# Splitting the first loads over three DMA queues, and the second group's patch products in another PSUM bank

**Trace summary.** How to read it: one execution, slowest core, us unless ns; L and a number is a source line. 1 busy time by engine, 2 the same in 40 slices (tenths; PEclk the granted TensorE clock), 3 DMA queues, 4 the chain that set the end, 5 groups by cost and what they waited for, 6 DMA issues and landing times.

```text
span 283.3 us, 5987 instructions
## 1 busy us (share of the span) xinstructions
PE 234.6 (83%) x1489; PEld 192.6 (68%) x1490; DVE 193.0 (68%) x698; ACT 154.6 (55%) x438; POOL 110.7 (39%) x121
## 2 busy tenths in 40 slices
PE   0579799999999999798989949999999999994000
PEld 0557688879888979476666637888888888883000
DVE  1531989788887879877669875666656666663194
ACT  0334458666666658657534313666666656665162
POOL 0300000073635445272755000666666566566000
PEclk9997999999999999979999997999999999999555
DMA  6989914060716010010110212323223233210796
GB/s 206 339 276 355 344 57 171 2 207 21 227 29 209 20 41 28 28 41 19 47 41 30 57 47 58 85 79 89 82 76 88 84 84 86 79 37 22 205 292 175
DMA packets 31413, 31.61 MB, mean 112 GB/s; under 512 B 4322, under 2 KB 27275, under 8 KB 30496
## 3 DMA queue, kind: packets, MB, share of 16 engines
q1 hardware_dynamic: 25128, 23.55, 27.9%
q0 software_dynamic: 3392, 6.36, 6.7%
q10 hardware_dynamic: 2872, 1.45, 1.9%
HBM read 22.82 MB, written 9.03 MB: 112 GB/s over the span
## 4 chain that ended last, share of the span: by engine, by line
PE 74%; DVE 10%; ACT 4%; issue 4%; DMA 3%; ACTq 2%; SPq 1%; POOLq 0%; POOL 0%; DVEq 0%
PE bank L1448 15%; PE bank L1186 13%; PE bank L1468 9%; PE bank L1201 6%; PE bank L1457 4%; PE bank L1269 3%; PE bank L1382 2%; PE bank L1439 2%; DMA xd<-y_dram 2%; DVE sh_h L1003 2%; PE bank L1369 2%; PE bank L1200 2%; PE bank L1370 2%; PE bank L1273 2%; PE bank L1232 2%
## 5 line engine op out<-in xcount | busy, mean ns | idle before, releaser
L730 POOL DMA_INDIRECT xs_dram<-xd,pos_i x50 | 52.4, 1047 | 86.1 <-DVE pos_i L915 73.3
L746 POOL DMA_INDIRECT y_dram<-att,goal x56 | 55.0, 983 | 52.3 <-ACT att L675 29.2
L1186 PE MATMUL bank<-wt,xp_both 128*128 128x128 f32 x288 | 38.9, 291 | 0.0
L656 ACT ACTIVATE att<-bank 128x256 f32<-128x256 f32 x56 | 21.5, 383 | 31.3 <-PE bank L1448 31.3
L1186 PEld LDWEIGHTS bank<-wt,xp_both 128*128 128x128 f32 x288 | 37.6, 205 | 1.2 <-issue 0.4
L1121 DVE CAST xsT_h<-bank 128x128 fp32r<-128x128 f32 x56 | 16.3, 292 | 29.6 <-PE bank L1439 29.6
L1468 PE MATMUL bank<-w_sb,att 128*128 x224 | 34.9, 279 | 0.0
L1468 PEld LDWEIGHTS bank<-w_sb,att 128*128 128x128 f32 x224 | 29.4, 192 | 0.6 <-issue 0.2
L1448 PE MATMUL bank<-xp_both,xsT_h 128*128 x56 | 27.3, 488 | 0.9 <-DVE xsT_l L1124 0.4
L1140 DVE TENSOR_TENSOR att<-att,bank 128x256 f32<-128x256 f32 x56 | 23.0, 411 | 1.8 <-ACT att L656 1.8
L1448 PE MATMUL bank<-xp_both,xsT_l 128*128 x56 | 22.6, 403 | 0.0
(11 more groups left out here) (199 smaller groups left out, 491.0 us busy)
## 6 DMA issues: line engine op xcount, KB each, us to landing
xp_both<-in_patches SPq DMA_DIRECT2D x7, 1152.0 KB, 5.0
xs<-xs_dram SPq DMA_DIRECT2D x56, 64.5 KB, 1.8
xd<-y_dram SPq DMA_DIRECT2D x8, 384.0 KB, 6.3
w<-in_w SPq DMA_DIRECT2D x2, 1024.0 KB, 8.3
y_dram<-att,goal POOLq DMA_INDIRECT x56, 2.3
xs_dram<-xd,pos_i POOLq DMA_INDIRECT x50
hrow<-in_txt SPq DMA_DIRECT2D x2, 384.0 KB, 10.1
wt<-in_w_tok SPq DMA_DIRECT2D x2, 320.0 KB, 5.9
```

What stands on the lines that cost most here:

```text
L656: A(hs[q][:], bank[2 + q][:, 0:HID], ACT.Silu).then_inc(silu_done[at], 1)
L730: nc.gpsimd.indirect_dma_start(out=xs_dram[:, :], out_offset=bass.IndirectOffsetOnAxis(ap=pos_i[0:rows, j, k:k + 1], axis=0), in_=xd[0:row ...
L746: nc.gpsimd.indirect_dma_start(out=y_dram[:, :], out_offset=bass.IndirectOffsetOnAxis(ap=goal[u][:, 0:1].bitcast(I32), axis=0), in_=ys[u][ ...
L1186: M(bank[7][:, 0:D], xp[p][:, k, :], wt[:, k, :], start=(k == 0), stop=False)
```

**Old kernel.**

| what | value |
|---|---|
| time, median of 3 (lowest, highest) | 285.09 us (284.8, 287.1) |
| profiled execution: its own time, its span | 285.14 us, 283.3 us |
| PE, DVE, ACT, POOL busy | 234.6, 193.0, 154.6, 110.7 us |
| mean granted clock of TensorE | 0.942 |
| ScalarE ends its last load issue, its table load runs | 7.41 us, 7.44 to 8.72 us |
| constants (`cst`): issued, then time to landing | 1.64 us, 7.2 us |
| first group's products begin and end | 10.46 us, 18.24 us |

**Task.**

```python
def reference(x, txt, tok_W, tok_b, cls, pos, Wqk, bqk, lepe_w, lepe_b, gate_w, gate_b, w1, w3, w2, sw1, sw3, sw2):
    patches = ...                                   # [16, 64, 2352]
    tokens = einsum("bpi,hi->bph", patches, tok_W) + tok_b
    h = concatenate([concatenate([cls, tokens], 1) * pos, txt], 1)     # [16, 193, 128]
    x = layernorm(h)
    q, k = split(elu(x @ Wqk + bqk) + 1)            # 8 heads of 16
    z = 1 / (q . mean(k) + 1e-6)
    kv = rope(k)^T x / 193
    h = h + rope(q) kv * z + depthwise_conv3(x, lepe_w) + lepe_b
    t = layernorm(h)
    shared = (silu(t @ sw1) * (t @ sw3)) @ sw2
    idx = top2(t @ gate_w.T + gate_b);  p = sigmoid(top2 values of t @ gate_w.T), normed to a sum of 1
    return h + shared + sum over the two experts e of p_e * ((silu(t @ w1[e]) * (t @ w3[e])) @ w2[e])
```

**Patch.** The four pieces of the first-layer weights are issued by ScalarE instead of SyncE; SyncE issues the patches alone. Six small loads (`bq_in`, `posb`, the first group's text, `cols`, `gateb_sb`, `dest_sb`) go from ScalarE to GpSimd, behind its memsets. The constants are issued behind the second piece of the weights, `wqk_sb` behind the fourth. The products of group 1 go to bank 3, so they no longer wait for VectorE to have read those of group 0; all four parts of them move ahead, two of them ahead of the first group's projections, one ahead of its transposes. The transposes into bank 3 wait for VectorE's reading instead.

```diff
@@ -338,13 +338,10 @@
 
         @block.sync
         def _(sp):
-            w_of_block = w_tok[0:KB * P, :].rearrange("(q k) h -> q k h", k=KB)
-
             def patches_of(g):
                 return patches[g * IN_D:g * IN_D + KB * P, :].rearrange("(q k) t -> q k t", k=KB)
 
             for i, (a, b) in enumerate(FIRST):
-                sp.dma_start(wt[:, a:b, :], w_of_block[:, a:b, :]).then_inc(first_loaded[i], 16)
                 sp.dma_start(xp[0][:, a:b, :], patches_of(0)[:, a:b, :]).then_inc(first_loaded[i], 16)
             sp.dma_start(wt_rest[:], w_tok[KB * P:IN_D + 1, :]).then_inc(s_wtok, 16)
             sp.wait_ge(ones_set, 2)
@@ -417,14 +414,12 @@
             A = nc.scalar.activation
             act.dma_start(cls_in[:, 0, :], cls[:, :].broadcast_to([B, D])).then_inc(s_cls, 16)
             act.dma_start(cls_in[:, 1, :], pos[0:1, :].broadcast_to([B, D])).then_inc(s_cls, 16)
-            act.dma_start(cst[:], consts[:, :]).then_inc(s_cst, 16)
+            w_of_block = w_tok[0:KB * P, :].rearrange("(q k) h -> q k h", k=KB)
+            for i, (a, b) in enumerate(FIRST):
+                act.dma_start(wt[:, a:b, :], w_of_block[:, a:b, :]).then_inc(first_loaded[i], 16)
+                if i == 1:
+                    act.dma_start(cst[:], consts[:, :]).then_inc(s_cst, 16)
             act.dma_start(wqk_sb[:], wqk[:, :]).then_inc(s_wqk, 16)
-            act.dma_start(bq_in[:], bqk[:, :].broadcast_to([4, 2 * D])).then_inc(s_bq, 16)
-            act.dma_start(posb[:], pos[1:1 + P, :]).then_inc(s_pos, 16)
-            act.dma_start(hrow[:, 1:3, :], txt[0:2].rearrange("b t d -> t b d")).then_inc(txt_loaded[0], 16)
-            act.dma_start(cols[:], small[:, :]).then_inc(s_cols, 16)
-            act.dma_start(gateb_sb[:], gate_b[:, :].broadcast_to([P, E])).then_inc(s_cols, 16)
-            act.dma_start(dest_sb[:], dests[:, :]).then_inc(s_ids, 16)
             act.preload_act_table_set("natural_log_exp_and_others")
 
             def inverse_log(g):
@@ -703,6 +698,12 @@
             for i in range(2):
                 nc.gpsimd.memset(xr[i][:], 1.0).then_inc(ones_set, 1)
             nc.gpsimd.memset(pad[:], 0.0).then_inc(pad_set, 1)
+            pool.dma_start(bq_in[:], bqk[:, :].broadcast_to([4, 2 * D])).then_inc(s_bq, 16)
+            pool.dma_start(posb[:], pos[1:1 + P, :]).then_inc(s_pos, 16)
+            pool.dma_start(hrow[:, 1:3, :], txt[0:2].rearrange("b t d -> t b d")).then_inc(txt_loaded[0], 16)
+            pool.dma_start(cols[:], small[:, :]).then_inc(s_cols, 16)
+            pool.dma_start(gateb_sb[:], gate_b[:, :].broadcast_to([P, E])).then_inc(s_cols, 16)
+            pool.dma_start(dest_sb[:], dests[:, :]).then_inc(s_ids, 16)
             pool.wait_ge(s_cst, 16)
             for table, at in ((cosx, C_COS), (sinx, C_SIN)):
                 for t in range(3):
@@ -786,7 +787,7 @@
             def patch_rows(g):
 
                 dve.wait_ge(tok_done, g + 1)
-                V.tensor_tensor(hrow[:, 3 * g, :], bank[7][:, 0:D], posb[:], ALU.mult).then_inc(hp_done, 1)
+                V.tensor_tensor(hrow[:, 3 * g, :], bank[3 if g == 1 else 7][:, 0:D], posb[:], ALU.mult).then_inc(hp_done, 1)
 
             def patch_stats(g):
                 dve.wait_ge(hp_done, g + 1)
@@ -1176,18 +1177,19 @@
             def tokens(g, part):
                 p = g % 2
                 first, end = ((0, 5), (5, 10), (10, 15), (15, KB + 1))[part]
+                ps = bank[3 if g == 1 else 7]
                 if first == 0:
-                    after(pe, hp_done, g)
+                    after(pe, hp_done, 0 if g == 1 else g)
                     after(pe, x_loaded[p], 32 * (g // 2 + p))
                 for k in range(first, min(end, KB)):
                     if g == 0 and k in FIRST_AT:
 
                         pe.wait_ge(first_loaded[FIRST_AT[k]], 32)
-                    M(bank[7][:, 0:D], xp[p][:, k, :], wt[:, k, :], start=(k == 0), stop=False)
+                    M(ps[:, 0:D], xp[p][:, k, :], wt[:, k, :], start=(k == 0), stop=False)
                 if end > KB:
                     if g == 0:
                         pe.wait_ge(s_wtok, 32)
-                    M(bank[7][:, 0:D], xr[p][0:KR + 1, :], wt_rest[:], start=False, stop=True).then_inc(tok_done, 1)
+                    M(ps[:, 0:D], xr[p][0:KR + 1, :], wt_rest[:], start=False, stop=True).then_inc(tok_done, 1)
 
             def turn_rows(g):
 
@@ -1247,6 +1249,8 @@
             def turn_turned(g):
 
                 after(pe, h2_done, g)
+                if g == 0:
+                    pe.wait_ge(hp_done, 2)
                 feature_rows(bank[3], rr).then_inc(qrT_done, 1)
 
             def sums(g):
@@ -1326,25 +1330,29 @@
             M(bank[5][:, 0:D], ft_c[0:1, D:2 * D], xcls[0:1, :], start=True, stop=True).then_inc(cls_pe, 1)
 
             pe.wait_ge(small_set, 4)
-            for i in range(G):
-                if i >= 1:
+            tokens(1, 0)
+            turn_rows(0)
+            tokens(1, 1)
+            project_most(0)
+            project_rest(0)
+            tokens(1, 2)
+            tokens(1, 3)
+            for i in range(1, G):
+                if i > 1:
                     tokens(i, 3)
-                    turn_queries(i - 1)
+                turn_queries(i - 1)
                 if i >= 2:
                     turn_second(i - 2)
-                if i >= 1:
-                    sums(i - 1)
-                    turn_turned(i - 1)
+                sums(i - 1)
+                turn_turned(i - 1)
                 if i >= 2:
                     gate(i - 2)
                 turn_rows(i)
-                if i >= 1:
-                    attend(i - 1)
+                attend(i - 1)
                 project_most(i)
                 if i + 1 < G:
                     tokens(i + 1, 0)
-                if i >= 1:
-                    mixed_rows(i - 1)
+                mixed_rows(i - 1)
                 project_rest(i)
                 if i + 1 < G:
                     tokens(i + 1, 1)
```

**Outcome.** The kernel now needs 0.92% more time.

| what | before | after |
|---|---|---|
| median of 15 runs (lowest, highest) | 284.93 us (284.2, 287.1) | 288.4 us (285.89, 292.05) |
| ratio, 95% interval | | 1.0092 [1.0059, 1.0125] |
| profiled execution: its own time, its span | 285.14, 283.3 us | 287.81, 286.0 us |
| mean granted clock of single runs | 0.939 (25 runs beside the experiments) | 0.931 (17 runs) |

The ratios here leave disturbed executions out, so they can be smaller than the quotient of the medians. The kernel became slower by 0.9%, about 2.6 us; 281.9 us was forecast, with a range of 279.6 to 284.6.

A forecast was written before the change was run, and what follows sets the result against it. TensorE was taken as held by loads and short ScalarE and VectorE chains until 35 us, then nearly always busy. Saving 3.4 us (1.2 included) less 0.2 for DMA gave 285.1 less 3.2, 281.9 us, range 279.6 to 284.6.

The forecast's parts named there:

- Eight issues instead of ten let that chain: Kernel start: fewer ScalarE load issues let the chain to TensorE's first transpose, at 10.27 us, start a microsecond or two earlier.
- As long as the constants, now behind two pieces of weights, land no later: Kernel start: condition for the earlier class row chain; the bias that the class projection needs hangs on the constants too.
- the first term: Kernel start: class projection, at 15.09 us before, comes earlier by at most 1.27 us, taken as 1.2.
- a sum of 3.2: Whole kernel: 3.4 us saved in the head, the 1.2 included, with 0.2 us estimated lost to DMA.
- its way to the other side: Head: constants, bias or position rows land 3 to 4 us later, the fill gives back only part: 287 us.
- The idle time filled by group 1's products: TensorE's 1.69 us idle at 18.78 us takes five products; projections end at 23.4 against 26.84 us.
- The 0.85 us of a projected tile: TensorE's head: time counted for each projected tile at full clock, three projections ending at 23.4 us.
- by the same 3.4 us: After the projections: VectorE's ELU and rotation chain keeps its length, so group 1's rows move 3.4 us earlier.
- what is saved in the head should reach the end: From 36 us on TensorE is busy nearly all the time, so savings in the first 35 us carry through.

**Why the prediction was wrong.**

The main cause of the measured outcome, 0.9% slower, is the loading: with the new queues alone and TensorE's order as before the trace was 1.9 us late from the first group's products to the last group's, and the ratio was 1.015 [1.010, 1.020], from three single times. Within that part it is the six small loads on GpSimd's queue. From 2 to 12 us that queue took 20.0% of the DMA engines' time for 0.24 MB, and with the six loads taken off it and all else as changed, the class projection started at 14.93 instead of 16.81 us and the ratio fell from 1.0092 to 1.0015 [0.9984, 1.0047]. In that kernel the loads changed their place along with their queue, and the two effects were not separated. The other part, TensorE's new order, gains in the head and gives it back through the clock: alone it left the time as it was (1.0009 [0.9975, 1.0042]).

Point by point:

- "Eight issues instead of ten let that chain", the class row's, "start a microsecond or two earlier": it did. ScalarE's table load began at 5.21 instead of 7.44 us, and the normed class row was ready at 7.6 instead of 10.1 us. Nothing came of it.
- "As long as the constants, now behind two pieces of weights, land no later": this condition failed, and with it the first term. The constants landed at 11.46 instead of 8.85 us, the query/key weights at 16.7 instead of 9.9 us, and the class projection started 1.72 us later where 1.2 us earlier was forecast. That is an error of 2.9 us in a sum of 3.2. The prediction did name this as its way to the other side, but gave it small weight: slower had a chance of 0.09. That its 287 us for this case came near the measured time is partly luck, since it knew nothing of the clock that took 3.7 us in the trace (below). It looked at how soon the loads are issued, and not at what they compete for: the DMA engines' busy share before was 0.77 from 0 to 10 us and 0.90 from 10 to 20 us, which left little to gain by issuing earlier. The Trainium skill says the same in "DMA: Bandwidth & Descriptors", section "Rules for kernel authors": spreading DMAs over the issuing engines doesn't help bandwidth, since all run on the same 16 DMA engines, and only saves issue time. The traces of these two kernels agree: 306 GB/s before, 298 GB/s after, from 2 to 12 us. With the six loads off GpSimd's queue and the first loads still on two queues it was 339 GB/s in the same stretch, so what stands on the queues did change the rate.
- The idle time filled by group 1's products: right. From group 0's last product to the end of the three projections the kernel before takes 9.1 us (17.75 to 26.84) and the kernel after 6.9 us (19.53 to 26.4), with the clock at 1.00 instead of 0.79 from 20 to 28 us. The forecast counted 2.2 us for it. With the order changed alone, group 1's normed rows were transposed at 31.54 instead of 34.23 us, and 0.5 us of that 2.7 us was already there at group 0's last product, which leaves 2.2 us again. (The 0.85 us of a projected tile is right, but the row given for it shows 0.64; the bias matmul ahead takes the other 0.21.)
- That group 1's rows move "by the same 3.4 us", and that "what is saved in the head should reach the end": this step failed too. The products that were moved ahead had filled TensorE's time until VectorE's rotation ended. Without them TensorE stands still for 1.38 us and then for 1.35 us, 2.9 us apart in start, where the kernel before has 0.20 and 1.36 us and stays at full clock. In the kernel after, 10.2 us at 1.2 GHz followed, from 32.4 us on; from group 1's transposes to group 2's last product it took 12.8 us instead of 9.1, a loss of 3.7 us. Ten matmuls of no use in each pause, added to the changed kernel, kept the clock at 1.00 and brought the ratio to 0.9996 [0.996, 1.0032]. The Trainium skill says, in "TensorE: Matmul & The Clock Gate", section "What's actually happening", that the throttled state is the default and activity releases the throttle; the filled pauses agree with it, with a clock of 1.00 from 28 to 36 us. The prediction had even read a clock of 0.78 around the old idle time in a row, and counted only what would vanish, not what new pauses would bring.
- In the two traces the parts add up: the changed kernel is 1.8 us late at group 0's last product, 0.4 us early at group 1's transposes, where 3.4 us early was forecast, and 3.3 us late from group 2's last product to the last group's. Over all runs they add up less neatly. Each of two repairs alone took back nearly the whole loss (1.0015 with nothing on GpSimd's queue and the pauses open, 0.9996 with the pauses filled and the loads as changed), though each leaves the other part in place. The length at half clock in the head was 10.2 us in the profiled execution of the changed kernel and 3.4 us in each of four variants that leave the pauses open. The times of the changed kernel that count in its ratio go from 285.89 to 290.01 us, with mean clocks from 0.941 down to 0.925.

What stays open: why the half clock lasted 10.2 us in one trace and 3.4 us in four others was not found, nor how often the long one occurs. With the order changed alone, the trace is still 1.6 us ahead at the last group's products, yet the median equals that of the kernel before (ratio 1.0009 [0.9975, 1.0042]). Over all runs the mean clock was 0.930 there against 0.939, which is by an estimate 39.5 us at half clock against 34.6 us, counted as twice the missing share of the clock times the span. Part of that lies behind the groups, where the traces show zero to two stretches at each of two places, near 120 and near 170 us. Whether and why these depend on the head wasn't settled. Nor was the part of the loss with the queues alone that goes beyond the 1.9 us of its head.

**What to carry to other kernels.**

Where the DMA engines are nearly full, issuing loads sooner on another queue need not bring them sooner: ask what each queue's packets cost, and try to keep small loads off GpSimd's queue as long as bigger ones that TensorE waits for are under way. Work that fills another engine's waiting time is doing something even if it could run earlier: before moving it, look at what pause it leaves, and whether the clock stays up through it. And when a term of the sum hangs on "as long as X lands no later", X is what has to be estimated.

**What the runs showed of the hardware.**

- GpSimd's queue brought its loads at 133 us of engine time for a MB (20.0% of 16 engines over 10 us for 0.24 MB), against 48 for SyncE's queue (42.9%, 1.44 MB) and 45 for ScalarE's (36.5%, 1.30 MB) in the same stretch. In the kernel before, where the same small loads were among the 0.64 MB of ScalarE's queue, that queue needed 57. The Trainium skill, in "DMA: Bandwidth & Descriptors", section "Issuing engine by pattern", calls the queues of Sync and Scalar generally faster. Here the price fell on the other queues' loads: the query/key weights took 12.3 us from issue to landing instead of 7.8, while GpSimd's own loads, which no longer stood behind the constants and these weights, landed sooner (the text after 7.0 us instead of 9.4, the position rows after 6.2 instead of 8.1).
- Where the new order's pauses were left open, the clock fell to half in all five profiled executions: once during the first pause (1.38 us), once 0.2 us behind it, and three times at or during the second (1.35 or 1.36 us). It fell there in none of the three in which both were filled. The stretch lasted 10.2 us in the kernel after and 3.4 us in the other four. In the kernel before, pauses of 0.20 and 1.36 us in the same place were followed by none.
- The first twenty matmuls of the patch products took 3.9 to 4.6 us in every kernel and sixteen later ones 2.05 to 2.11 us, though the rows give a granted clock of 1.00 for both. At a granted clock of 0.50, ten took 2.13 us in the kernel after, so in TensorE's first microseconds the clock row doesn't account for the matmuls' length.
